# Drive products of a state-space scan in a PSUM bank, and new step orders, in an eight-core transformer kernel

**Profile.** One profiled execution on the slowest core, in us unless ns is written; L12 is line 12 of the kernel. 1 busy time (PEld: TensorE's weight loads), 2 busy tenths in 40 slices (PEclk: granted clock), 3 DMA queues, 4 the chain that ended last, 5 costly groups with the idle time before them and its releaser, 6 DMA issues. The chain is left out here.

```text
span 652.5 us, 8102 instructions; the slowest of 8 cores (640.9 to 652.5 us)
## 1 busy us (share of the span) xinstructions
PE 548.2 (84%) x2720; PEld 365.4 (56%) x2720; DVE 400.8 (61%) x799; ACT 366.2 (56%) x802; POOL 154.0 (24%) x128
## 2 busy tenths in 40 slices
PE   7599997897599998849997997888868876698998
PEld 2276765575345676425755675666644532365775
DVE  1445767774204445475787865447679999796644
ACT  1356775874657555637777774753753544443222
POOL 0421102110000000031112300323346732664243
PEclk7858998999789999868999997899989985799899
DMA  7970000000023444000000000524443110434353
GB/s 245 270 237 1 2 0 1 2 1 1 1 80 130 161 135 140 1 0 2 2 1 0 1 2 5 122 72 109 91 129 88 42 51 14 110 89 104 88 126 89
DMA packets 31448, 44.76 MB, mean 69 GB/s; under 512 B 2608, under 2 KB 28176, under 8 KB 31152
## 3 DMA queue, kind: packets, MB, share of 16 engines
q1 hardware_dynamic: 30832, 43.30, 23.9%
q10 hardware_dynamic: 576, 0.95, 0.5%
HBM read 37.39 MB, written 6.85 MB: 68 GB/s over the span
## 5 line engine op out<-in xcount | busy, mean ns | idle before, releaser
L558 POOL TENSOR_TENSOR work<-work 128x512 f32<-128x512 f32 x44 | 57.4, 1310 | 115.9 <-DMA work<-expert_weight_rows 58.5
L542 ACT ACTIVATE work<-psum 128x512 f32<-128x512 f32 (+1 forms) x68 | 39.2, 581 | 77.3 <-PE psum L514 71.0
L514 PE MATMUL psum<-work,w_up 128*128 128x256 f32 x256 | 71.9, 408 | 7.3 <-DVE work L620 4.4
L522 PE MATMUL psum<-work,w_down 128*128 128x256 f32 x256 | 68.9, 393 | 5.1 <-POOL work L558 4.4
L514 PEld LDWEIGHTS psum<-work,w_up 128*128 128x128 f32 x256 | 51.1, 205 | 25.4 <-issue 10.0
L620 DVE SCALAR_TENSOR_TENSOR work<-work,psum 128x512 f32<-128x512 f32 (+1 forms) x68 | 44.6, 661 | 30.7 <-ACT work L542 30.4
L522 PEld LDWEIGHTS psum<-work,w_down 128*128 128x128 f32 x256 | 47.8, 194 | 19.4 <-POOL work L558 9.9
L1386 POOL TENSOR_TENSOR work<-work 128x512 f32<-128x512 f32 x16 | 23.1, 1446 | 150.5 <-DVE work L1343 150.5
L1507 ACT ACTIVATE work<-psum,work 128x192 f32<-128x192 f32 (+1 forms) x128 | 44.9, 399 | 16.2 <-DVE work L1515 16.1
L1304 PE MATMUL psum<-wqkv,xn 128*128 128x512 f32 x96 | 50.5, 639 | 3.6 <-DVE xn L145 2.6
L857 DVE TENSOR_TENSOR_SCAN rel_k<-work 128x512 f32<-128x512 f32 x32 | 49.4, 1547 | 3.6 <-ACT work L758 3.0
(11 more groups left out here) (203 smaller groups left out, 1143.9 us busy)
## 6 DMA issues: line engine op xcount, KB each, us to landing
work<-expert_weight_rows SPq DMA_DIRECT2D x64, 256.0 KB, 4.3
position_scores<-work SPq DMA_DIRECT2D x8, 768.0 KB, 3.7
work<-position_scores SPq DMA_DIRECT2D x8, 512.0 KB, 3.8
w_up<-in_up_weights SPq DMA_DIRECT2D x1, 2048.0 KB, 17.4
w_down<-in_down_weights SPq DMA_DIRECT2D x1, 2048.0 KB, 20.5
mix<-in_mix_weights SPq DMA_DIRECT2D x2, 789.0 KB, 11.6
wq<-state_readout_rows SPq DMA_DIRECT2D x2, 512.0 KB, 5.1
wk<-state_readout_rows SPq DMA_DIRECT2D x2, 512.0 KB, 4.4
```

The lines of the kernel that those rows point to most:

```text
L514: ins = nc.tensor.matmul(up[:, n * SEQ:(n + 1) * SEQ], b.w_up[:, pair * 128:(pair + 1) * 128], self.xn, start=True, stop=True)
L522: ins = nc.tensor.matmul(self.sum, b.w_down[:, q * self.PER_ROUND + n], self.gate_h[q % 3][:, n * SEQ:(n + 1) * SEQ], start=q + n == 0, st ...
L542: nc.scalar.activation(part(self.tanh_h[p % self.TURNS]), part(self.ups[p % self.TURNS]), ACT.Tanh, scale=0.5).then_inc(self.tanh, 1)
L558: return queue.tensor_tensor(h, h, self.weights[load % 2][:, p % self.PER_LOAD], ALU.mult)
```

**Timings so far.**

| what | value |
|---|---|
| median of 3 runs | 653.65 us (648.95 to 656.68) |
| the profiled execution: time, span of its slowest core | 654.48 us, 652.5 us |
| spans of the 8 cores | 640.9 to 652.5 us |
| granted TensorE clock of the cores | 0.911 to 0.955 |
| PE busy | 548.2 us (84%) |
| DVE busy | 400.8 us (61%) |
| ACT busy | 366.2 us (56%) |
| POOL busy | 154.0 us (24%) |

**Task.**

```python
x = x + 0.5 * local_ffn(layernorm(x))       # local attention of window 64 and a gated unit, two layers
x = x + attention(layernorm(x))             # 8 heads, relative positions
x = x + 0.5 * local_ffn(layernorm(x))
x = x + 0.5 * experts(layernorm(x))         # 64 experts, top 8
x = x + state_space(layernorm(x))           # here the change acts
x = x + 0.5 * experts(layernorm(x))

def state_space(x):                         # 256 channels, 16 states
    x_z, gate = split(x @ in_w + in_b)
    x_conv = silu(conv(x_z, conv_w) + conv_b)
    Bm, Cm = x_conv @ B_w + B_b, x_conv @ C_w + C_b
    dt = softplus(x_conv @ dt_w + dt_b)
    dA = exp(dt[..., None] * A)             # "decay"
    # for each token t, state n:  h = dA_t * h + dt_t * x_t * B_t   (the last term is the "drive")
    # y_t = sum over n of h * C_t
    y = (y + x_conv * Dp) * silu(gate)
    return y @ out_w + out_b
```

**Patch.** Each scan gets a PSUM bank (4 or 5, the one that the experts of the same sequence use for their sum before and after) for its drive, in place of three SBUF buffers. On DVE the drive of a state and its scan are now two steps with two letters, so DVE has its own number of steps. A drive waits for the scan before it, a scan for its own drive. All step orders are other ones: those of the two feed-forward parts and of the tail.

```diff
 class StateSpace:
-    TURNS, DRIVES = 4, 3
+    TURNS = 4
     LAG = 3
     STEPS = PRELUDE + STATES + LAG + 2
+    VECTOR_STEPS = PRELUDE + 2 * STATES + 2
...
-        self.drives = [conv, e, carve(2 * SEQ)]
+        self.drive = bank(b, drive_bank)
...
-        elif 0 <= j <= STATES:
-            if j == 0:
+        elif self.PRELUDE <= k < self.PRELUDE + 2 * STATES:
+            j, scan = divmod(k - self.PRELUDE, 2)
+            if k == self.PRELUDE:
...
-            if j < STATES:
+            if not scan:
                 dve.wait_ge(self.spread_b, j // 2 + 1)
-                if j >= self.DRIVES:
-                    dve.wait_ge(self.scanned, j - self.DRIVES + 1)
-                drive = self.drives[j % self.DRIVES].rearrange("p (c n) -> p c n", c=2)
-                v.tensor_tensor(drive, self.u, self.sides[j % 2].unsqueeze(1).broadcast_to([128, 2, SEQ]), ALU.mult).then_inc(self.driven, 1)
-            if j >= 1:
-                n = j - 1
-                dve.wait_ge(self.driven, n + 1)
-                dve.wait_ge(self.decay, n + 1)
-                if n >= self.TURNS:
-                    dve.wait_ge(self.added, n - self.TURNS + 1)
-                v.tensor_tensor_scan(self.states[n % self.TURNS], self.decays[n % 2], self.drives[n % self.DRIVES], 0.0, ALU.mult, ALU.add).then_inc(self.scanned, 1)
+                if j >= 1:
+                    dve.wait_ge(self.scanned, j)
+                v.tensor_tensor(self.drive.rearrange("p (c n) -> p c n", c=2), self.u, self.sides[j % 2].unsqueeze(1).broadcast_to([128, 2, SEQ]),
+                                ALU.mult).then_inc(self.driven, 1)
+            else:
+                dve.wait_ge(self.driven, j + 1)
+                dve.wait_ge(self.decay, j + 1)
+                if j >= self.TURNS:
+                    dve.wait_ge(self.added, j - self.TURNS + 1)
+                v.tensor_tensor_scan(self.states[j % self.TURNS], self.decays[j % 2], self.drive, 0.0, ALU.mult, ALU.add).then_inc(self.scanned, 1)
...
 FIRST_ORDER, SECOND_ORDER, all four strings each: other orders of the same letters
 TAIL_ORDER, all five strings: other orders; "vector" has 13 more letters S and 13 more s:
-    "vector": "EEeeSEEEeEEEFeEEeEfEEeEEeSeSSeeSSeSSeSeSsSSeeSeSeeSeSeeSeeSeeSssSsSSSSsSSsSssFsFsFsFssFsssFsssFFsFsFFFsFsFssssFFffFfFfFFFfffffffffffffFffFffFfff",
+    "vector": "EeEeEeEEeEEeEESEfEEeeEEESSeSeeSSSeeSSeSSeSSeSeSeSSeSSeSSSeSesSSeeeFSSeSSSSsSsSsSSSSSsSsSsssssFssFFsFsssssssFssFsFsFssssFssFssFssssFsFssFFffFFffFFFFfffffFFFfffffffffffffff",
```

More of the change, by code:

```diff
@@ L437 @@
     ROUNDS = PAIRS // PER_ROUND
-    STEPS = PRELUDE + ROUNDS + LAG + 2
+    STEPS = VECTOR_STEPS = PRELUDE + ROUNDS + LAG + 2
     TURNS = 2
@@ L637, with __init__ @@
     LOADS = STATES // PER_LOAD
-    TURNS, DRIVES = 4, 3
+    TURNS = 4
     LAG = 3
     STEPS = PRELUDE + STATES + LAG + 2
-    def __init__(self, nc, b, sem, carve, seq, c_rows, c_areas, states, sum_bank, side_bank, after, earlier):
+    VECTOR_STEPS = PRELUDE + 2 * STATES + 2
+    def __init__(self, nc, b, sem, carve, seq, c_rows, c_areas, states, sum_bank, side_bank, drive_bank, after, earlier):
         self.nc, self.b, self.c_rows, self.after = nc, b, c_rows, after
@@ L844, in vector @@
                 dve.wait_ge(self.u_ready, 1)
-            if j < STATES:
+            if not scan:
                 dve.wait_ge(self.spread_b, j // 2 + 1)
-                if j >= self.DRIVES:
-                    dve.wait_ge(self.scanned, j - self.DRIVES + 1)
-                drive = self.drives[j % self.DRIVES].rearrange("p (c n) -> p c n", c=2)
-                v.tensor_tensor(drive, self.u, self.sides[j % 2].unsqueeze(1).broadcast_to([128, 2, SEQ]), ALU.mult).then_inc(self.driven, 1)
-            if j >= 1:
-                n = j - 1
-                dve.wait_ge(self.driven, n + 1)
-                dve.wait_ge(self.decay, n + 1)
-                if n >= self.TURNS:
-                    dve.wait_ge(self.added, n - self.TURNS + 1)
-                v.tensor_tensor_scan(self.states[n % self.TURNS], self.decays[n % 2], self.drives[n % self.DRIVES], 0.0, ALU.mult, ALU.add).then_inc(self.scanned, 1)
-        elif j == STATES + self.LAG:
+                if j >= 1:
[8 more added lines that the diff above has]
+                v.tensor_tensor_scan(self.states[j % self.TURNS], self.decays[j % 2], self.drive, 0.0, ALU.mult, ALU.add).then_inc(self.scanned, 1)
+        elif k == self.PRELUDE + 2 * STATES:
             dve.wait_ge(self.added, STATES)
@@ L865, in vector @@
                 v.tensor_tensor(self.x_c[:, c], self.x_c[:, c], self.gate[:, c], ALU.mult).then_inc(self.y_ready, 1)
-        elif j == STATES + self.LAG + 1:
+        elif k == self.PRELUDE + 2 * STATES + 1:
             dve.wait_ge(self.out, 1)
@@ L872 @@
 class Store:
-    PRELUDE, STEPS = 0, 1
+    PRELUDE, STEPS, VECTOR_STEPS = 0, 1, 1
     def __init__(self, b, seq, out, after, rows_out):
@@ L924, in add_others @@
             scan = units[f"scan_{seq}"] = StateSpace(nc, b, self.named(f"scan_{seq}"), self.carve, seq, A["c_rows"][seq], dead[seq], b.rel_k[:, seq * StateSpace.TURNS:(seq + 1) * StateSpace.TURNS],
-                                                     (2, 0)[seq], (3, 1)[seq], (first.done, 1), first.norm)
+                                                     (2, 0)[seq], (3, 1)[seq], sum_bank, (first.done, 1), first.norm)
             again = Carve(b)
@@ L940, in steps @@
                 unit = self.units[f"{kind}_{seq}"]
-                steps[letters[seq]] = iter([(unit, k) for k in range(begun.at[engine] if unit is begun.guest else 0, unit.STEPS)])
+                steps[letters[seq]] = iter([(unit, k) for k in range(begun.at[engine] if unit is begun.guest else 0, unit.VECTOR_STEPS if engine == "vector" else unit.STEPS)])
         return steps
@@ L1722 @@
 FIRST_ORDER = {
[L1723 to L1726, removed]
+    "tensor": "PPPPPPGPPGSPPGPGTPSPGTPGTSPTPGVTGPTPGTVGTVSMPMPTMSMMTMMTSTPPVPTTPVTPTVPMPPMMSMMMMPPTPPSPTPSPTPTTPVPTVTSTVPPTMTSTMVTMSTVMTMTMTVMMMMMMMM",
@@ L1727 @@
+    "scalar": "PPPNPPPPPGGNPSGPSPPTGPTSSGNTPGTSPGTPSTGPTPGTGNSSPMPMTSMMTMSTTPSPTPSTTPTNPPNMPPMMMMSPPTSPPSSPTPPTNTSPTPSTPTNTSSTPPTSTMSTMTSSMTMTMTMMMMM",
+    "vector": "PPPPPPPPSSSPSGHPSPSPHPPGHPGHPSSMSMUMMUHMSGUMUSUGHSPPUHPHPPMPMPMMPMSSMSSPPSSHPPPPHGHPSPSHUUHMSSHUGUGSSMUMUGMHMHMGMMMMMM",
+    "gpsimd": "GPPGPGPGGGPPPPGGGG",
 }
 SECOND_ORDER = {
-    "tensor": "PPPPPPPPSTPPPTPSTVPTSTPPTPPTPVTVSMTPMPMTSMMTSMTMTPPVPTPTVTPVPMPPMSMMTMMPMPPPSTPVTPPSTPTTPPVTSTVMTPPTMSMVTMMSMTMTGGVTGTGTVGMGMMGGMMGMGM",
@@ L1730 @@
-    "scalar": "PPPPPPNPPNSSPPTPTPSTSTPTSPNPSTPTPPTNSSTPMPMTSSMMTMTSTSPPTPTPTPNPPPNMMSMTMMPPSPPTPSSPTPNTSTPSPTPTTNSSTPPMTMSSMTMMTSTGSGTGGGTTGMMGGMMGGM",
-    "vector": "PPPPPPSPSPHSSPPHSPPSPPHPHSSPMUUMSSHMMUMSMUSUUHHGPPPHPPMPSSMPMPMMMHSSPPPSPHSPPHPSHSPUMUSSHMUUMSMMMSHUUGHGGHGMGMGGMMGGMM",
-    "gpsimd": "PPGPPPPGGPGPGGGGGG",
+    "tensor": "PPPPPPPPSPPPPTSTPTVTPPSTPVTPTPTVSMTPMPTMSTVMMMTMSTPPPTVPTPVTPMPPMSMMMTMPMPPPTSPPTPSTVPTVTPPTVTSMTPPTMSMVTMSMMTMTGGVGTTGVTGMGMGMGGMGMMM",
+    "scalar": "PPNPPPPNPPPSPSPPTTSTPSTPNPTSSTPPTPTNSSTPMPTMSSMMTMTSTPPSPTTPPTPNPPMNMSMTMMPPSPPTSPSTPPTSTNSPTPTPTNSSTPPMTMSSMTMMTSTGSGGTGTTGGMGMGGMGMM",
@@ L1733 @@
+    "vector": "PPPPPPPPSSHPSPSHPSSPPPHPHSSPMUUHSSMMUMUMHMSUSPPUHPHPPMPSMSPMPMMMSHSPPSSPHPPPHGPHSSPMUUHSSMUUMSHMMSMUUHGGGGHMGGMGGMGMMM",
+    "gpsimd": "PPPGGGGPGPPPPGGGGG",
 }
 TAIL_ORDER = {
-    "tensor": "EeEeEEeeEEEEEEeEEeeEESSeSeeSSSeeSeSSSeSeSSeeeSSeSeeSeeeSsSssSsSsSSSsSsSsFFsFFsssFFsFssssFssFFssFFFssFFsFsFsfffFFFffFFfFffffffffffffffffFff",
-    "scalar": "eEEeEEEEEEeEEeEeEeeSSeSeeSeSSSeSeeSSSeSeeSSSeeeSeeSSsSsSssSSssFssFFFsFsssFsFsssssFFssFsFsFFFFFFffFfFfFFfFfffffffffffffffff",
-    "vector": "EEeeSEEEeEEEFeEEeEfEEeEEeSeSSeeSSeSSeSeSsSSeeSeSeeSeSeeSeeSeeSssSsSSSSsSSsSssFsFsFsFssFsssFsssFFsFsFFFsFsFssssFFffFfFfFFFfffffffffffffFffFffFfff",
@@ L1740 @@
-    "gpsimd": "SFsEessefEESeeEESeEEEEESESSeseSfeeefsSFeeeSeSSSeefFFeSSeeSeeSSSsfSsSSSSssssssFFssFFssssFFsFsFFssFFFFFFFFffffffffffffffff",
-    "sync": "eSEsESEESEeESefFeFSEEeeeeeeSSseseSSSeeeSeSesSFFsfSeSSfsFssFsFssssssFFsFFFFFfFFFFffffffffffffffOo",
+    "tensor": "eEeEEEeEEEeeEEEEEeeEESSeSSeeSeSSeeeSSeeSSeSeeSeeSSeSeeSSssSSssSSsSSSsSssFFsFFsssFFssFssFFFsFssFsFsFsssFsFsffFfFFFffFFffFfffFffffffffffffff",
+    "scalar": "eEEeEEeeeEEEEEEEEeeSSeSeeSeSSSeSeSeeSeSeeSSeSSeeeSSSsSsSSssSsssFssFFFsFssFssFssFsFFsFsFssFFsFFffFFffFFfFFfffffffffffffffff",
@@ L1742 @@
+    "vector": "EeEeEeEEeEEeEESEfEEeeEEESSeSeeSSSeeSSeSSeSSeSeSeSSeSSeSSSeSesSSeeeFSSeSSSSsSsSsSSSSSsSsSsssssFssFFsFsssssssFssFsFsFssssFssFssFssssFsFssFFffFFffFFFFfffffFFFfffffffffffffff",
+    "gpsimd": "effEsEEESEESSeeESfEFefeEESEseSseSeeseseeeeSFSSefeSSseeSeSeeSsSSSSSSFSFSssssssFsFsFFFssFsFssFssFsFFFFFFFFffffffffffffffff",
+    "sync": "esEeEeEeEEsSFEsSEEeFsSseeeeSeFSSeeeSeeeFfSSSSefSSeSSSfsssfssFFFssFFFsFsssFFFFFFFffffffffffffOffo",
 }
```

**Predicted.** DVE was taken as the limit where the scans run, 477 to 594 us. Scans save 10.5 us, hand-overs cost 2 to 3, net about 8, of which 6 reach the end; reordering adds 2: 645.5 us, range 635 to 656.

**Outcome.** The edit saved 2.9% of the run time.

| what | before | after |
|---|---|---|
| median of 4 runs | 654.13 us (648.95 to 656.68) | 639.52 us (633.65 to 653.22) |
| the profiled execution: time, span of its slowest core | 654.48 us, 652.5 us | 633.65 us, 631.6 us |
| granted TensorE clock of the cores | 0.911 to 0.955 | 0.938 to 0.950 |
| PE, DVE, ACT, POOL busy on the slowest core | 548.2, 400.8, 366.2, 154.0 us | 532.6, 394.1, 365.4, 145.2 us |

The ratio of after to before is 0.9706, with a 95% interval of 0.9625 to 0.9787: the kernel became 2.9% faster, some 19 us. The median after includes two runs in which the cores of one die ran at a lower clock; the ratios in this document leave such runs out, so this one shows more than the medians. It also takes in a fifth run of the changed kernel, of 632.85 us.

What follows compares the result with a forecast made beforehand.

Steps and rivals of the forecast that it cites:

- DVE and POOL delay each other: State-space scans, 477 to 594 us: with both DVE inputs in SBUF the scan takes 1547 ns mean, shortest near 1.21 us.
- the scan would fall to about 1.22 us: State-space scans: reading the drive from PSUM saves 32 x 0.33 = 10.5 us of DVE time.
- a scan is slow when POOL's product starts beside it: State-space scans: a scan takes 1.83 us when POOL's product over SBUF starts beside it, against near 1.21 us at its shortest.
- the strict chain of drive and scan: State-space scans: one drive bank loses the early starts of 0.07 to 0.08 us in 64 hand-overs, costing 2 to 3 us.
- 6 of the 8 us net on DVE: Scan stretch: about 8 us net off DVE, 6 reaching the end, as DVE is not the limit in all of it.
- The way to the other side: Scan stretch: strict chain and new orders' waits pay back the shorter scan; about 661 us, slower by over 1% given 0.16.
- what the forecast feared of the new orders: New step orders put waits where another engine had slack, paying back the shorter scan in DVE idle time; about 661 us.
- the feed-forward orders bring 2 us: Feed-forward and attention stages, 0 to 470 us: reordering can go either way, counted as 2 us of gain.

**Why the prediction had the direction and less than half of the size.**

The main cause of the measured 2.9% (ratio 0.9706, interval 0.9625 to 0.9787) is two things that help each other in the scan stretch, which runs from the first scan to the end of the second state space. DVE is the limit there, 104.9 us busy of 119.8. With the drive in PSUM, POOL no longer holds up the scan, which fell from 1547 to 1215 ns. The new tail orders and separate steps keep DVE fed when its work gets shorter. The bank alone gave 0.7% (stretch 119.3 to 114.7 us), the orders and steps alone 1.1% (114.5 us), both 2.9% (103.4 us). That both are worth more than their sum is seen best in the stretch, 15.9 us against 9.4; in the ratios, with their intervals, it only just shows. The stretch gives 15.9 us of the gain. The 3.9 us by which the first scan came earlier are of the size by which kernels of equal orders differ from profile to profile, and remain unexplained.

The prediction was 645.5 us, 8 us less than before; the ratio of 0.9706 stands for 19 us less. Point by point:

- That DVE and POOL delay each other when both of DVE's inputs lie in SBUF, and that the scan would fall to about 1.22 us: right. It took 1.215 us, and 32 scans save 10.6 us, against 10.5 us forecast. With the drive kept in SBUF and POOL's product of states and C cut to two columns the scan took 1254 ns, which shows that POOL is the cause and not the place of the operand. By the rule in the Trainium skill, "SBUF — State Buffer", section "Who interferes with whom", a DVE instruction with two SBUF inputs contends with a GpSimd instruction that reads SBUF, and one with at most one does not; by its section "Summary: rules for kernel authors" the one that is issued second is blocked until the first has finished. The traces agree but for a small, steady difference. With the drive in SBUF a scan began at 559.41 us beside a POOL product that ran until 560.40 us, and took 2.08 us: 0.99 us of the product was left, and the scan took 0.87 us more than the 1.21 us of a free one. The next POOL product took 2.19 instead of 1.27 us. Before the change, the 179 scans that began while a POOL product was running took longer by what was left of it less 0.13 us in the mean, and 63 without one took 1.22 us.

```profile
559.13 1.27 POOL L793 TENSOR_TENSOR rel_k<-rel_k,w_out 128x512 f32<-128x512 f32 x1
559.41 2.08 DVE L858 TENSOR_TENSOR_SCAN rel_k<-work 128x512 f32<-128x512 f32 x1
560.36 2.19 POOL L558 TENSOR_TENSOR work<-work 128x512 f32<-128x512 f32 x1
```

- That a scan is slow when POOL's product starts beside it: right about the pair, wrong about the order. The scan of 1.83 us that this was read from had begun at 563.46 us, while an expert product on POOL was running since 562.93 us; POOL's next product, which began at 564.16 us inside the scan, was the one that was lengthened by it, to 2.19 us. The 14 scans that began before the POOL product beside them kept 1.20 us.

```profile
562.93 1.27 POOL L558 TENSOR_TENSOR work<-work 128x512 f32<-128x512 f32 x1 [2.77 <-DMA work<-expert_weight_rows]
```

- That the strict chain of drive and scan costs 2 to 3 us in hand-overs, the moments in which one DVE instruction follows another that it waits for: about half of what it costs. In the median of the 8 cores, the time by which DVE's instructions of the stretch overlap their predecessors fell from 7.0 to 5.1 us, and its gaps of up to 0.15 us grew from 1.7 to 4.5 us, 4.7 us together; with the bank and the old orders it was 6.2 us. In these lines of after a drive begins 0.11 us after the end of the scan, where before it began up to 0.08 us ahead of it:

```profile
542.01 1.22 DVE L858 TENSOR_TENSOR_SCAN rel_k<-work,psum 128x512 f32<-128x512 f32 x1
543.31 1.27 POOL L793 TENSOR_TENSOR rel_k<-rel_k,w_out 128x512 f32<-128x512 f32 x1 [0.79 <-DVE rel_k L858]
543.34 0.70 DVE L851 TENSOR_TENSOR psum<-work,psum 128x512 f32<-128x512 f32 x1
```

- That 6 of the 8 us net on DVE would reach the end: somewhat too much for what it described. With the bank and the old orders the kernel gained 4.5 us (0.69%), as the hand-overs cost more and the scans' wait for the decay grew from 3.0 to 6.6 us. The way to the other side, in which new waits eat up the shorter scan, was thus real, but it took back a part and not more than all; and what the forecast feared of the new orders, waits where another engine had slack, is the reverse of what they did.
- That the feed-forward orders bring 2 us: wrong. Alone they gave a ratio of 1.0012 (0.9978 to 1.0046).
- The step that failed is what the sum left out. The prediction counted the new orders for 0 to 470 us only, and gave the tail orders no term of their own, though the tail is where DVE is the limit. It took DVE's idle time there, 14.7 us in the median of the 8 cores, as fixed or as something that could grow. With the new orders and steps it was 10.6 us with the drive in SBUF and 9.2 us after the change, against 18.6 us with the bank and the old orders. On top of the bank they are worth a ratio of 0.9706 / 0.9931 = 0.977, some 15 us: more than everything that the prediction counted.

What the orders and steps do is shown by DVE's waits for ACT in the stretch: 9.3 us with the bank and the old orders, and 0.5 us after the change. More decay buffers in the old orders did not do the same: with a third one the scans' wait for decays was 7.1 us, against 6.6 us with two, and the time the same (ratio 0.9928). Which string did it, and what the separate steps add, stays open.

**What to carry to other kernels.**

A slow instruction with a wide spread of durations (here 1193 to 2320 ns for equal work) can be a wait counted as busy time; look at what runs beside its slow and its fast cases, and where DVE and POOL work side by side, give DVE's two-input instructions one input from PSUM. When the limiting engine's work gets shorter in a fixed interleaving, its partners come too late: forecast the shorter work and the idle time of the limiting engine as two terms, and count new orders in the stretch where that engine is the limit. Neither part shows its full worth alone (0.7% and 1.1% here, 2.9% together).

**What the runs showed of the hardware.**

- Of DVE and POOL, both pay: with the drive in SBUF and the new orders, POOL's expert product rose to 2010 ns in the mean in the stretch and POOL's busy time was 73.3 us, against 1267 ns and 56.9 us with the drive in PSUM. Under the old orders, before the change, it was 1399 ns. The new orders start more POOL products inside scans (12 of 13 expert products of a core in the stretch, against about 3 of 14), so the same conflict costs POOL more.
- Which instruction waits is decided by which begins first. Before the change 179 scans that began beside a running POOL product took 1.69 us in the mean, and 14 that began before it 1.20 us, while the 78 POOL products of the 8 cores that began inside a scan took 2.12 us in the mean, against 1.27 us.
- A DVE product of 128 x 512 that writes PSUM instead of SBUF took 696 instead of 675 ns with the old orders, and 695 instead of 687 ns with the new ones. A scan that reads one input from PSUM took 1215 ns, no more than one over SBUF with POOL quiet (1.22 us).
